# Attention over gathered rows on one Trainium2 core: VectorE's scaling reads its weights from PSUM instead of SBUF

### What is the reference?

```
kj    = k[src] + e                       # e = edge_weight * We
alpha = einsum(q[dst], kj) / sqrt(32)    # one score per edge and head
ex    = exp(alpha - amax[dst])           # amax: maximum over the edges of one destination
w     = ex / (denom[dst] + 1e-16)        # denom: sum of ex over those edges
msg   = (v[src] + e) * w                 # the weight scales 32 channels of its head
out   = segment_sum(msg, dst) + x @ Ws + bs
```

### What was edited?

ScalarE's `grow` stays. Two more ScalarE instructions per group (`grow_out`) take the same exponential of the same columns of bank 7, 64 elements per partition each, and write it to spare PSUM columns: 408 to 471 of bank 4 for the even quads of the group, and of bank 6 for the odd ones (`weight_out`). The first stands right behind `grow` in slot 4, the second in slot 5. `weigh` takes its second operand from there, and its first operand and its output stay in `ring`, in SBUF. `share` now waits for the first two of the three ScalarE instructions, and `weigh` of the group's second quad for the third.

```
+        def weight_out(q):
+            return bank[4 + 2 * (q % 2)][:, (QUAD - 1) * SW:(QUAD - 1) * SW + G * HEADS // 2].rearrange(
+                "p (h s t) -> p h s t", t=QUAD, h=HEADS)
...
+            def grow_out(at, q):
+                of_slots = grown_out.rearrange("p (x k t) -> p x k t", k=2, t=QUAD)[:, :, q:q + 1, :]
+                act.activation(weight_out(q).rearrange("p h s t -> p (h s) t"),
+                               of_slots.rearrange("p x k t -> p x (k t)"), ACT.Exp).then_inc(grown, 1)
...
                     if s == 4 and linking:
                         grow(at, b)
+                        grow_out(at, 0)
+                    if s == 5 and linking:
+                        grow_out(at, 1)
...
             def share(at, b):
-                at.wait(grown, 1, 0)
+                at.wait(grown, 3, -1)
...
             def weigh(at, back, q):
-                here = ring[:, (at.b + back) % 2, q * QUAD:(q + 1) * QUAD, :]
-                values = here[:, :, FEAT:KV].rearrange("p t (h c) -> p t h c", h=HEADS)
-                dve.tensor_tensor(values, values, repeat(here[:, :, LEAD:LEAD + HEADS].unsqueeze(3), 3, HC), ALU.mult
-                                  ).then_inc(weighted, 1)
+                here = ring[:, (at.b + back) % 2, q * QUAD:(q + 1) * QUAD, FEAT:KV]
+                values = here.rearrange("p t (h c) -> p t h c", h=HEADS)
+                shares = weight_out(q)[:, :, q // 2:q // 2 + 1, :].rearrange("p h s t -> p (s t) h")
+                if q == 1:
+                    at.wait(grown, 3, 3 - 3 * back)
+                dve.tensor_tensor(values, values, repeat(shares.unsqueeze(3), 3, HC), ALU.mult).then_inc(weighted, 1)
```

### What does the profiler show before the change?

How to read it: one execution, slowest core, us unless ns; L and a number is a source line. 1 busy time by engine, 2 the same in 40 slices (tenths; PEclk the granted TensorE clock), 3 DMA queues, 4 the chain that set the end, 5 groups by cost and what they waited for, 6 DMA issues and landing times. The chain is left out here.

```text
span 3177.9 us, 60089 instructions
## 1 busy us (share of the span) xinstructions
PE 2140.8 (67%) x13048; PEld 1784.0 (56%) x13049; DVE 2054.2 (65%) x5492; ACT 1130.5 (36%) x3527; POOL 1920.8 (60%) x2110
## 2 busy tenths in 40 slices
PE   4556999975676677667767675666666666667650
PEld 3434899964565565556656543555555555555540
DVE  5555222235777777777777675677777777777666
ACT  1000344422344343344444431343344444443343
POOL 3600111127777777777777335777777777777727
PEclk6665899985667767776776686667777777786765
DMA  7889211124444444444444514444444444444432
GB/s 214 225 250 271 83 36 39 37 78 130 129 122 130 128 128 121 128 130 128 128 123 123 54 52 121 130 131 123 126 129 130 127 121 126 130 130 124 109 33 74
DMA packets 276093, 385.16 MB, mean 121 GB/s; under 512 B 121804, under 2 KB 207772, under 8 KB 275676
## 3 DMA queue, kind: packets, MB, share of 16 engines
q0 software_dynamic: 80768, 220.05, 25.1%
q1 hardware_dynamic: 145628, 163.04, 16.5%
q10 hardware_dynamic: 49536, 0.55, 0.9%
HBM read 360.42 MB, written 23.02 MB: 121 GB/s over the span
## 5 line engine op out<-in xcount | busy, mean ns | idle before, releaser
L1326 POOL DMA_INDIRECT wide<-kv,a_source x1664 | 1679.1, 1009 | 536.3 <-issue 470.3
L1357 PE MATMUL psum<-wide 128*128 128x136 f32 x3328 | 743.0, 380 | 316.7 <-DVE acc L1555 312.0
L1346 PE MATMUL psum<-wide,a_hot_t 128*128 x3328 | 692.1, 372 | 245.8 <-DVE wide L1474 140.4
L1357 PEld LDWEIGHTS psum<-wide 128*128 128x128 f32 x3328 | 627.7, 269 | 409.5 <-DVE acc L1555 321.1
L1346 PEld LDWEIGHTS psum<-wide,a_hot_t 128*128 128x128 f32 x3328 | 595.8, 266 | 314.9 <-issue 308.0
L1555 DVE TENSOR_TENSOR acc<-acc,psum 128x136 f32 x1664 | 488.9, 294 | 303.9 <-issue 124.5
L1413 ACT ACTIVATE a_edge_q<-psum 128x16 f32<-128x16 f32 x416 | 76.6, 184 | 1356.8 <-PE psum L1357 451.8
L1421 ACT ACTIVATE wide<-iota_n,a_spot 128x128 f32<-128x128 f32 x1664 | 526.7, 391 | 29.9 <-PE psum L1357 16.6
L1474 DVE TENSOR_TENSOR wide<-psum,wide 128x512 f32<-128x512 f32 x416 | 286.2, 688 | 290.0 <-DMA wide<-kv,a_source 277.8
L1425 ACT ACTIVATE wide<-wide,ones 128x512 f32<-128x512 f32 x416 | 300.3, 722 | 13.5
L1477 DVE TENSOR_REDUCE a_score<-wide 128x16 f32<-128x512 f32 x416 | 286.4, 688 | 14.3
(11 more groups left out here) (254 smaller groups left out, 2054.6 us busy)
## 6 DMA issues: line engine op xcount, KB each, us to landing
acc<-in_edge_attr SPq DMA_DIRECT2D x344, 192.0 KB, 3.4
a_place<-places SPq DMA_DIRECT2D x104, 512.0 KB, 4.1
wide<-kv,a_source POOLq DMA_INDIRECT x1664, 2.8
kv<-acc SPq DMA_DIRECT2D x49, 128.0 KB, 1.7
kv<-p_pairs SPq DMA_DIRECT2D x49, 128.0 KB
c_node<-drec ACTq DMA_DIRECT2D x344, 1.5 KB
a_cut<-breaks SPq DMA_DIRECT2D x208, 8.1 KB
acc<-in_x SPq DMA_DIRECT2D x49, 64.0 KB, 1.8
```

What stands on the lines that cost most here:

```text
L1326: pool.indirect_dma_start(out=ring[:, at.b, n, :], out_offset=None, in_=kv[:, :], in_offset=bass.IndirectOffsetOnAxis(ap=source[at.b][:, n ...
L1346: last = pe.matmul(query_out(q)[:, t, :], hot_t[:, q * QUAD + t, :], queries_of(m, held[q % 2 * QUAD + t]), start=True, stop=True, skip_gr ...
L1357: last = pe.matmul(sum_out(q, t), hot[q % 2][:, t, :], ring[:, (at.b + back) % 2, q * QUAD + t, LEAD:KV], start=True, stop=True, skip_grou ...
```

### How long did it take before?

| | us |
|---|---|
| median of 3 runs | 3176.68 |
| profiled execution | 3179.64 |
| its span, first to last instruction | 3177.90 |
| GpSimd busy | 1920.8 |
| TensorE busy (matmul) | 2140.8 |
| VectorE busy | 2054.2 |
| ScalarE busy | 1130.5 |

### What was predicted before the run?

The prediction took GpSimd's gathers to set the pace: profiled 3179.64 − 40.6 (`weigh` hold) + 3.1 (waits) + 0 + 0 + 0 = 3142.1 us, or 3139 us against the median runs; range 3118 to 3162, likeliest case 3124 to 3152.

### Faster or slower?

The kernel now needs 1.0% less time.

The changed kernel takes 3142.6 us (median of 4 runs, 3142.40 to 3143.35) against 3175.9 us before (median of 4, 3169.33 to 3176.99): ratio 0.990, with a 95% interval of 0.9883 to 0.9917. The prediction was 3139 us. The profiled execution of the changed kernel has a span of 3140.9 us, 37.0 less than before.

A forecast was written before the change was run, and what follows sets the result against it.

The forecast's parts named there:

- GpSimd sets the pace: Attention layers: 832 gathers at 0.954 plus 0.306 us make 1048 of a layer's 1095 us; VectorE trails.
- The hold of `weigh`: Gathers starting under `weigh`, with both inputs in SBUF, run long; reading weights from PSUM removes 40.6 us (bounds 0 and 40.6).
- rival B: Something else in `weigh`, such as its output, holds GpSimd: no change, 3177 us; chance 0.06.
- `make_hot` stays: Gathers overlapping VectorE's `make_hot` hold 54.5 us of excess; the shifted phase makes no difference, bounds ±13 us.
- Rival A: Only part arrives: gathers freed from `weigh` run into `make_hot`, 22 us come back, 3161 us; chance 0.15.
- rival C: More gain: the new phase misses `make_hot` more often, 3126 us; chance 0.07.
- The waits that come next: GpSimd, running closer to the slot TensorE must have finished, loses 3.1 us more in waits (bounds 0 and 10).
- each layer's window falls by about 19 us: Sign for the forecast: each attention layer, from first to last gather, gets about 19 us shorter.
- Duration of `weigh`: New `weigh` on VectorE takes 0.69 us against 680 ns; 4 us in all, hidden by waiting for rows.
- rival D: Slower: `weigh` reading PSUM at that step is slow; 3325 us at 2.5 times its time, 3467 at three; chance 0.04.
- ScalarE's two instructions: Two more 64-element ScalarE instructions per group, 0.21 us each, 22 us in all, covered: cost 0, or 22 without cover.

The follow-up runs named there:

- the kernel with nothing in the three columns: Changed kernel with queries' one-hot tiles made on ScalarE, against the kernel before; no gather excess under `weigh` or over `make_hot`, no extra waits: 3089.9 us, ratio 0.9742.
- The two experiments on the operand: Changed kernel with `weigh` reading weights from SBUF in all quads (3177.9 us, ratio 1.0019) or only odd quads (3167.6 us, 0.9983), each against the kernel before.

### Why was the prediction right, and where two of its steps were not?

**GpSimd sets the pace: right.** In every kernel of the table the layers' time goes by the gathers' durations and GpSimd's waits: 1662 gaps of 0.306 us and 1662 gathers of 0.954 (the last of each layer lies outside) make 2094 us, and the kernel with nothing in the three columns takes 2093. With the columns added, this comes out 1 to 9 us too long in each, as the plain gather's median is 0.947 to 0.950 in all but the first.

**The hold of `weigh`: right, in size too.** 40.6 us forecast, 40.3 gone (40.6 to 0.3). The two experiments on the operand, and the small instructions of two SBUF inputs, leave no other cause standing; rival B (no change) fell with the result. By the records' own times 196 gathers start under `weigh` before, and not 172, with 41.1 us of excess; the additional ones come at its very end, where nothing holds them.

**`make_hot` stays, at no difference: wrong by a little more than its bounds.** It lost 14.3 us where I allowed ±13. The failing step is "In the present trace they are hit at all phases". They are hit at some phases far more than at others, because the two holds are linked. Here is the kernel before:

```profile
878.27 0.67 DVE L1532 TENSOR_TENSOR wide<-wide 128x512 f32<-128x512 f32 x1
878.49 1.27 POOL L1326 DMA_INDIRECT wide<-kv,a_source  x1 [0.30 <-issue]
...
879.94 0.75 DVE L1465 TENSOR_SCALAR a_hot_t<-a_place,lane 128x1024 f32<-128x1024 bf16 x1
880.07 1.43 POOL L1326 DMA_INDIRECT wide<-kv,a_source  x1 [0.30 <-issue]
```

A held gather goes on 0.13 us ahead of the end of `weigh`, and the next one starts 1.26 us after that. `make_hot` comes three adds behind `weigh`, and so this next gather starts 0.12 to 0.13 us into it. There it is held for nearly the whole instruction. In this trace 34 gathers follow a held one in this way and lose 0.48 us each, 16.3 us together; the others that start under `make_hot` lose 0.20. In the changed kernel none does, which is worth 34 × 0.28, some 9 of the 14.3 us; the rest is phase that nothing isolates. The table's column agrees: 49.8 to 54.5 us where `weigh` holds, 46.3 where half of it does, 39.4 and 40.2 where it doesn't. Rival A saw that "the periods match", but gave the match to the freed gathers; it belonged to the held ones. The cause that rival C names, a phase that misses `make_hot` more often, was in fact at work.

**The waits that come next: wrong in size.** I took 3.1 us with a bound of 10; it is 13.9 us more than before (3.1 to 17.0), and the sign "each layer's window falls by about 19 us" failed with it (27 and 11). The failing step is "VectorE's 277.8 us of waiting is 5.3 us per group, so there is room". That is a mean over groups, and the room is not where it is needed. Right behind the loop's turn VectorE has been still for 8 us, the lead of GpSimd (three quads) is gone, and in the slots that follow part of what GpSimd has gained is waited away. The clue stood in the page before, as the 124.5 us of "issue" in this line. I had read past it, as VectorE wasn't the bound.

```profile
L1555 DVE TENSOR_TENSOR acc<-acc,psum 128x136 f32 x1664 | 488.9, 294 | 303.9 <-issue 124.5
```

These two misses nearly cancel (−14.3 and +10.8 against the terms that I used), so that the forecast came this close is luck, and the sum looks better than its parts: −37.5 us forecast between the profiled executions, −37.0 measured between their spans. (The columns of the table add up to −40.7, the gather's line gives −37.1; the difference lies in rounding and in gathers outside both columns.) The forecast of 3139 is 3.6 us low, 3.0 of it because I took that off for the profiled execution of before being above the median; the changed kernel's runs all lie within 1 us of each other, and there was nothing to take off. One bound was also added wrongly: 13 us either way of 3139 is 3126 to 3152, and not 3124.

**Duration of `weigh`: better than taken.** 674 ns in the mean, 6 less than with both inputs in SBUF, where I took 10 more. Its lines, before and after (min/median/max ns):

```profile
L1532 DVE TENSOR_TENSOR wide<-wide x416: 666/681/728, 767.6 to 3079.9; 128x512 f32<-128x512 f32 x139
...
L1547 DVE TENSOR_TENSOR wide<-wide,psum x416: 660/676/682, 765.6 to 3042.8; 128x512 f32<-128x512 f32 x139
```

The 62 cycles more for an input in PSUM of the Trainium skill ("VectorE: DVE Perf Modes", section "The TRN2 errata") are not seen here; a step of 16 elements with each repeated 32 times costs nothing either, so rival D fell.

**ScalarE's two instructions: 218 ns each, taken as 0.21 us.** Their cost of 0 was perhaps a little low: with them and the waits alone the kernel is 0.2% slower (0.1 to 0.3).

### What carries over to other kernels?

Where an engine issues one short transfer after another, compare their median with their mean, and look up in the timeline what the long ones share; a mean 6% above the median on the pacing engine was here 92 us of 3178. Ask also what a delayed transfer does to the next one: a hold can set the phase for a second one. Moving one operand of another engine's instruction can be the cure. Before you count on an engine's slack, look for where in the round it has none.

### What was not expected of the hardware?

- A VectorE tensor_tensor of 0.68 us with both inputs in SBUF holds an indirect gather on GpSimd that starts under it, nearly until its end (1.218 us for 146 gathers, against 0.952 for 105 under an instruction with one input in PSUM). Small ones of 0.27 to 0.4 us with both inputs in SBUF do the same, even on a single partition. The inference of the Trainium skill in "SBUF — State Buffer", section "Who interferes with whom", that a tensor_tensor doesn't hold up descriptor writing, doesn't fit this; the same section's rule that two SBUF inputs contend with a GpSimd instruction that reads SBUF does.
- VectorE stands still at the loop's turn, up to 4 us in one layer and up to 8.4 in the other, in a body of the same instructions; written out, the stops go. That the two layers differ is not explained by any run. The Trainium skill ("Runtime: NRT & Kernel Launch", section "Instruction fetch mechanics") says that a taken branch to code outside a small window forces a fetch before execution goes on. The stops' place, and that they go with the branch, agree with this; the fetch itself was not tried. Writing out also removes what each engine works out at the loop's turn for its semaphore counts, and no run tells the two apart.
- How much such a hold costs depends on phase. A gather that follows a held one loses 0.48 us under `make_hot`, others lose 0.20. The same 416 `weigh` held gathers for 40.6 us with a loop and for 26.1 without, in one execution of each.
